# Regrouping TensorE's work within a unit of an attention and feed-forward layer, and moving VectorE steps between units

### What does this kernel compute?

```python
# x: (2, 1024, 256); 16 heads of 16, 8 key-value heads; feed-forward width 1024
mod = (silu(c) @ wmod).reshape(2, 6, 1, -1)
sa, ca, ga, sb, cb, gb = (mod[:, n] for n in range(6))
ga = sign(ga) * maximum(abs(ga), 0.25)          # gb likewise
h = layernorm(x) * (1 + ca) + sa
x = x + ga * attention(h, wq, wk, wv, wo)       # softmax(q k / 4) v, then wo
h = layernorm(x) * (1 + cb) + sb
gate, up = split(h @ ternary_quant(w_gate_up).T)
hidden = silu(gate) * up
x = x + gb * (rms_norm(hidden) @ ternary_quant(w_proj).T)
```

### Which lines change?

In units of AT_TOGETHER both parts of the scores are issued in a row. In feed-forward units the values come next, then gate-up of step s, then project of step s-1, which before came in the unit after its step. ScalarE's tanh stands behind both exponentials. In VectorE's order leave_pj, the three stages of finish and the steps of quantise stand at other units, and one instruction of quantise moves from step 1 to step 2.

```diff
--- before.py
+++ after.py
@@ -365,12 +365,15 @@
         AT_ATTN = (9, 17, 25)
         AT_TOP, AT_BOUNDS = 27, 29
 
-        AT_QUANTISE = ((0, 1, 2, 3, 4), (6, 7, 8, 9, 10), (13, 14, 15, 18, 19))
-        AT_SCALES = (None, 5, 12)
+        AT_QUANTISE = ((0, 1, 2, 3, 4), (6, 8, 10, 11, 12), (14, 15, 16, 18, 19))
+        AT_SCALES = (None, 5, 13)
         AT_W = 20
         AT_FFN = (10, 11, 12, 13, 14, 15, 16, 18, 19, 21, 22, 23, 24, 26, 27, 28)
-        AT_LEAVE = 21
+        AT_TOGETHER = (3, 8, 11, 12, 13, 14, 15, 16, 19, 22, 23, 24, 27, 28)
+        AT_LEAVE = 20
         AT_RMS = (22, 30)
+        AT_FINISH = (26, 27, 28)
+        AT_LAST_PJ = 30
         REST_WEIGHTS, REST_LN2, REST_H2 = 14, 28, 10
         MOD_ATTN, MOD_REST = (0, 1), (2, 5, 3, 4)
         LAG = 2
@@ -706,11 +709,11 @@
                             act.wait_ge(pv_used, i * UNITS + u - RING + 1)
                         act.wait_ge(scores_made, n + 1)
                         nc.scalar.activation(probs[:, u % RING, p], scores_bank(i, u, p)[:], ACT.Exp).then_inc(probs_made, 1)
-                        if p == 0 and ffn and u in AT_FFN:
-                            s = AT_FFN.index(u)
-                            act.wait_ge(gu_made, (i - 1) * STEPS + s + 1)
-                            nc.scalar.activation(tanh_g[:, s % 2, :], gu_ps[:, 0, :], ACT.Tanh,
-                                                 scale=tanh_scale[:]).then_inc(tanh_made, 1)
+                    if ffn and u in AT_FFN:
+                        s = AT_FFN.index(u)
+                        act.wait_ge(gu_made, (i - 1) * STEPS + s + 1)
+                        nc.scalar.activation(tanh_g[:, s % 2, :], gu_ps[:, 0, :], ACT.Tanh,
+                                             scale=tanh_scale[:]).then_inc(tanh_made, 1)
 
 
             act.wait_ge(norms_summed, 2 * BLOCKS)
@@ -1010,21 +1013,28 @@
             def turn(i, ffn, wide):
 
                 for u in range(UNITS):
+                    together = ffn and u in AT_TOGETHER
                     scores(i, u, 0, wide)
-                    if ffn and u in AT_FFN:
-                        gate_up(i, AT_FFN.index(u))
+                    if together:
+                        scores(i, u, 1, wide)
                     if u >= LAG:
                         weigh(i, u - LAG)
                     if u < LAG and ffn:
                         weigh(i - 1, UNITS + u - LAG)
-                    scores(i, u, 1, wide)
+                    if not together:
+                        scores(i, u, 1, wide)
+                    if ffn and u in AT_FFN:
+                        s = AT_FFN.index(u)
+                        gate_up(i, s)
+                        if s:
+                            project(i, s - 1)
                     if ffn:
                         if u in AT_WO:
                             project_attn(i, AT_WO.index(u))
                         if u in AT_H2:
                             turn_normed2(i, AT_H2.index(u))
-                        if u - 1 in AT_FFN:
-                            project(i, AT_FFN.index(u - 1))
+                        if u == AT_LAST_PJ:
+                            project(i, STEPS - 1)
                         if u in AT_RMS:
                             sum_squares(i, AT_RMS.index(u))
                     elif u == AT_TOP:
@@ -1390,8 +1400,8 @@
                     steps.then(v.tensor_scalar(size.bitcast(U16), w.bitcast(U16), MAGNITUDE, None, ALU.bitwise_and))
                 if op == 1:
                     steps.then(v.tensor_tensor(by_group(size), by_group(size), over_group(w_cut[:, r, :]), ALU.is_gt))
+                if op == 2:
                     steps.done(v.tensor_scalar(hat.bitcast(U16), w.bitcast(U16), SIGN, None, ALU.bitwise_and))
-                if op == 2:
                     steps.then(v.tensor_tensor(by_group(size), by_group(size), over_group(w_scale[:, r, :]), ALU.mult))
                 if op == 3:
                     steps.then(v.tensor_tensor(hat.bitcast(U16), hat.bitcast(U16), size.bitcast(U16), ALU.bitwise_or))
@@ -1553,8 +1563,8 @@
                     if u in AT_ATTN and u >= AT_FFN[0]:
                         take_quad(i, AT_ATTN.index(u))
                     if ffn:
-                        if 1 <= u - AT_RMS[0] <= 3:
-                            finish(i, 0, u - AT_RMS[0] - 1)
+                        if u in AT_FINISH:
+                            finish(i, 0, AT_FINISH.index(u))
                         if u == AT_RMS[1]:
                             leave_pj(i, 1)
                         if u == UNITS - 1:
```

### What does the profiler show before the change?

One profiled execution on the slowest core, in us unless ns is written; L12 is line 12 of the kernel. 1 busy time (PEld: TensorE's weight loads), 2 busy tenths in 40 slices (PEclk: granted clock), 3 DMA queues, 4 the chain that ended last, 5 costly groups with the idle time before them and its releaser, 6 DMA issues.

```text
span 433.1 us, 7409 instructions
## 1 busy us (share of the span) xinstructions
PE 400.8 (93%) x2764; PEld 171.4 (40%) x2764; DVE 292.3 (67%) x719; ACT 301.8 (70%) x378; POOL 98.6 (23%) x136
## 2 busy tenths in 40 slices
PE   7999978799999999999999999999999999999883
PEld 7565521113323343343333443333334433357452
DVE  4977689995346757586467575855685758576774
ACT  2446479599988877877888777778887777721440
POOL 3043000000000043234001432340014323400770
PEclk9899989699999999999999999999999999999995
DMA  8934872000000202020200000001000000000001
GB/s 257 351 111 151 249 161 101 0 20 18 2 20 0 55 2 57 2 55 13 93 0 19 2 20 0 20 26 43 2 0 2 3 0 2 26 24 2 1 2 51
DMA packets 17799, 21.23 MB, mean 49 GB/s; under 512 B 2016, under 2 KB 15072, under 8 KB 17760
## 3 DMA queue, kind: packets, MB, share of 16 engines
q1 hardware_dynamic: 16480, 18.62, 14.4%
q0 software_dynamic: 480, 1.57, 1.0%
q10 hardware_dynamic: 800, 0.53, 0.4%
HBM read 13.90 MB, written 6.82 MB: 48 GB/s over the span
## 4 chain that ended last, share of the span: by engine, by line
PE 58%; DVE 22%; ACT 11%; issue 6%; POOL 1%; DMA 1%; DVEq 0%; ACTq 0%; POOLq 0%
PE pv L910 17%; PE scores L897 10%; ACT probs L708 9%; PE ffn L950 7%; PE ffn L964 5%; PE scores L820 4%; DVE w_pos L1497 2%; PE ffn L840 2%; DVE w_neg L1494 2%; PE pv L820 2%; PE scores L1079 2%; DVE w_neg L1216 1%; PE misc L927 1%; DVE pv_squares L1453 1%; PE ffn L927 1%
## 5 line engine op out<-in xcount | busy, mean ns | idle before, releaser
L708 ACT ACTIVATE probs<-scores 128x1024 f32<-128x1024 f32 x235 | 230.6, 1035 | 61.2 <-PE scores L897 60.5
L910 PE MATMUL pv<-probs,v_all 128*32 128x512 f32 x1024 | 139.3, 616 | 4.1 <-DVE pv_squares L1453 3.9
L897 PE MATMUL scores<-q_wide_op,k_wide_op 48*128 48x512 f16 x470 | 89.0, 390 | 5.5 <-ACT probs L708 4.0
L897 PEld LDWEIGHTS scores<-q_wide_op,k_wide_op 48*128 48x128 f16 x470 | 21.5, 93 | 126.1 <-ACT probs L708 101.2
L950 PE MATMUL ffn<-w_stage,w_gu_t 128*128 128x256 f16 x384 | 50.1, 273 | 6.1 <-DVE w_pos L1497 4.5
L1494 DVE SCALAR_TENSOR_TENSOR w_neg<-w_pos,ffn 128x256 f32<-128x256 f32 x48 | 20.2, 421 | 45.0 <-ACT w_pos L712 44.8
L612 POOL TENSOR_TENSOR w_neg<-w_pos 128x256 f32<-128x256 f32 x42 | 27.4, 652 | 93.0 <-DVE w_pos L1497 93.0
L950 PEld LDWEIGHTS ffn<-w_stage,w_gu_t 128*128 128x128 bf16 x384 | 33.7, 97 | 23.4 <-issue 18.3
L609 POOL TENSOR_TENSOR w_neg<-w_pos 128x256 f32<-128x256 f32 x6 | 4.0, 668 | 163.4 <-DVE w_pos L1497 111.7
L1216 DVE TENSOR_TENSOR w_neg<-w_pos,w_neg 128x256 f16<-128x256 f32 x48 | 34.4, 717 | 1.6
L910 PEld LDWEIGHTS pv<-probs,v_all 128*32 128x32 f32 x1024 | 20.5, 108 | 36.4 <-issue 30.9
(11 more groups left out here) (216 smaller groups left out, 450.2 us busy)
## 6 DMA issues: line engine op xcount, KB each, us to landing
q_wide_op<-q_scratch SPq DMA_DIRECT2D x32, 96.0 KB, 2.3
k_wide_op<-k_scratch SPq DMA_DIRECT2D x16, 192.0 KB, 3.6
x_sb<-_attn_hidden_states_dram SPq DMA_DIRECT2D x4, 512.0 KB, 8.5
w_stage<-in_L_ffn_w_gate_up_dram SPq DMA_DIRECT2D x2, 1024.0 KB, 13.5
q_scratch<-probs SPq DMA_DIRECT2D x8, 256.0 KB, 2.6
out_dram<-w_stage POOLq DMA_DIRECT2D x6, 256.0 KB, 2.6
w_bf<-in_L_wmod_dram SPq DMA_DIRECT2D x1, 1024.0 KB, 9.1
q_scratch<-probs SPq DMA_DIRECT2D x8, 128.0 KB, 3.0
```

The costliest lines, as they stand in the source:

```text
L708: nc.scalar.activation(probs[:, u % RING, p], scores_bank(i, u, p)[:], ACT.Exp).then_inc(probs_made, 1)
L897: ins = mm(scores_bank(i, u, p)[:, e, :], k_op[rows, 2 * g + p, kt * P:(kt + 1) * P], q_op[rows, i % 2, 2 * g + p, :], start=True, stop=True)
L910: ins = mm(pv_ps[32 * h:32 * h + 32, :], v_all[:, i // 2, g, kt, h // 2, :], probs[:, u % RING, h // 2, h % 2, :], start=(kt == 0), stop=( ...
```

### How long did it take before?

| what | before |
|---|---|
| median of three runs | 433.24 us (432.74 to 434.52) |
| the profiled execution, its time / span | 434.86 us / 433.1 us |
| TensorE matmul busy | 400.8 us (93%) |
| ScalarE busy | 301.8 us (70%) |
| VectorE busy | 292.3 us (67%) |
| GpSimd busy | 98.6 us (23%) |
| mean granted TensorE clock | 0.971 |
| chain that ended last: PE / DVE / ACT | 58% / 22% / 11% |

### What was predicted before the run?

TensorE was taken to set the pace in blocks 1 to 3 wherever feed-forward steps run. Net gain 1.7 us a block, 5 us in three, and 0.5 us lost: 433.2 - 5 + 0.5 = 428.7 us, range 424.0 to 433.0.

### What happened to the run time?

New time over old: 0.9947, so faster.

The median went from 434.52 us (12 runs, 432.74 to 436.07) to 431.59 us (12 runs, 430.32 to 435.00), 2.9 us or 0.67% less. The ratio over all runs is 0.9947, 0.53% faster, with a 95% interval of 0.9926 to 0.9969; it agrees with the means, 434.48 and 432.25 us. Forecast were 428.7 us from 433.24 us, 4.5 us or 1.05%. Four of the twelve runs after took 434.2 to 435.0 us with a mean granted clock of 0.975, the other eight 430.3 to 431.7 us with 0.983 to 0.984; the profiled execution (430.54 us, span 428.7 us) is of the second kind, and so the two spans differ by more than the medians.

The account below looks back on a forecast made before the run.

Parts of the forecast that it names:

- A joint: Blocks 1 to 3, TensorE: each joint costs about 0.10 us; a feed-forward unit goes from five joints to three.
- Sum of the order: Each of blocks 1 to 3: fewer joints, 0.2 us for each of 12 units, and regrouped units give 1.9 us less.
- its other terms: Units 3 and 8 gain a little; three more feed-forward units hold a project; four light units become ScalarE-bound at about 1.9 us.
- New waits at the quads: Three quads a block: weigh comes sooner while VectorE still splits hidden values; 0.5 us each, 1.5 us a block lost.
- Moving VectorE's newton steps: Behind unit 25: takes away gate-up's 1.03 us wait for VectorE; with small waits 1.3 us a block gained.
- In block 0 the wait moves from quad 0 to quad 1: Block 0: the 3.45 us wait and the slow clock after it move to quad 1; nothing to 1 us lost.
- The way to the other side: Joints do not shrink, as new VectorE waits fill them; block 0 loses 1.5 us; ends at 435.5 us; chance of slower 0.08.

### Why was the prediction right in direction and wrong in size?

The forecast was 428.7 us from 433.24 us, 1.05% faster; measured were 431.59 us against 434.52 us, 0.53% faster by the ratio over all runs. **The main cause of the measured outcome:** regrouping removes about 2.7 us of TensorE's time in each of the three woven blocks, but the values of a quad now wait 3.1 us a block for VectorE's transpose of the quad before; with 1.5 us less waiting at gate-up, 1.7 us of the 2.7 us come back as idle time. A block took 86.46 us before and 85.48 us after, at a granted clock of 1.00 in both, and the three blocks together 2.8 us less. The medians are 2.9 us apart, but the two numbers are not the same quantity: outside these blocks single executions differ by more than that, as said at the end of this part. That the time came out within 3 us of the forecast owes something to luck: two terms missed in opposite directions.

- *A joint, a change between differently tiled groups of matmuls, costs 0.10 us, and a steady unit shrinks from 3.16 to 2.95 us.* Right: the unit measured 2.95 us. With the scores unpaired again in 14 units a block the unit was 3.06 us and a block's occupied time 1.3 us longer, 0.09 us for each of 14 joints; half of that vanished in shorter waits, and the three blocks took 2.1 us more. The Trainium skill, "TensorEngine Tiling (Array Packing)", section "Key Properties", says that a change of tiling mode drains the engine; by that rule fewer changes cost less, and the traces agree, with 0.54 us for a project in front of scores and 0.44 us in front of another 128x128 product.
- *Sum of the order, 1.9 us a block.* Too small by itself. TensorE's waits in the block (those of 0.15 us or more in the timeline between the two transposes of quad 3) were 3.04 us before and 4.73 us after, while the block lost 0.98 us, so its occupied time fell by 2.67 us. Counted from the program, a woven block goes from 122 joints to 92; 2.67 us for 30 of them is 0.09 us each. The forecast sized the twelve steady units, 2.4 us, and gave no sizes for its other terms.
- *New waits at the quads, estimated at 0.5 us each, 1.5 us a block.* **This is the step that failed.** They measured 1.12, 1.00 and 1.00 us, 3.1 us a block, 1.6 us more than forecast; the order's larger saving (2.67 us for 1.9 us) and somewhat less waiting at gate-up (1.5 us for 1.3 us) made up for over half of that, so the block gained 0.98 us instead of 1.7 us. No row stood behind the 0.5 us. Before, a gate-up of 1 us stood between the transpose and the next quad's values; the new order took it away. VectorE reaches the transpose at units 17 and 25 only when the split of the hidden values of the step before is done (transpose at 254.66 us where the values were ready about 253.9 us, then 0.7 us for itself). With the transpose put ahead of the split the two waits fell from 1.00 to 0.43 us and the block from 85.48 to 84.31 us, the kernel to 429.14 us: the split accounts for 0.57 us of each wait, the transpose itself for most of the rest, and none of the 0.57 us was hidden behind ScalarE. The reason given, the split of hidden values, does not hold for the first of the three waits: there no feed-forward step has run yet in the block, and VectorE is late because it splits the feed-forward input (until 231.3 us, the transpose at 231.34 us).
- *Moving VectorE's newton steps, small instructions for the norm's reciprocal square root, is worth 1.3 us a block.* Too large for the old order, far too small for the new one. The wait of 1.03 us fell to 0.21 us, but alone on the old order the move gave 0.49 us a block and 1.5 us in all (432.83 us), as small waits came up in other units. Its real worth lay in something the forecast had not seen: in the new order the old place would have put VectorE's newton steps right ahead of quad 2's transpose, a wait of 3.2 us with a slow clock behind it. The new order without this move took 440.59 us, 1.4% slower than the kernel before, and a block 88.69 us instead of 85.48 us: there the move is worth 3.2 us a block. The two parts had to be counted together.
- *In block 0 the wait moves from quad 0 to quad 1, for nothing to 1 us lost.* Right in where it went and what it cost. The wait of 3.45 us at quad 0 became one of 4.28 us at quad 1, and the block took 68.43 us instead of 68.07 us; this placement alone on the old kernel gave a ratio of 1.0013 (0.9982 to 1.0043). One reading under it was wrong: VectorE was not busy without a break, as the row of its transpose of quad 1, at 93.56 us, shows 0.70 us of waiting for TensorE. It was a matter of VectorE's work in front of quad 1: with 5.3 us less of it there the block fell to 65.12 us and the kernel to 428.27 us.
- *The way to the other side: no shrinking joints, 435.5 us.* The terms of that sentence add to 435.3 us. There are fewer joints, and they paid. Being slower was nearer than that sentence said, though by another way, the wait of 3.2 us above.

What stays open: the spread between executions. In the traces of the eight kernels it lies outside the woven blocks, which repeat to 0.02 us wherever their code is the same. The stretch up to the first exponential took 57.3 to 57.4 us in three traces (granted clock 0.97) and 58.6 to 59.3 us in five (0.94), and the stretch from the last quad 3 to the end 47.6 us in four and 49.2 to 49.5 us in four, old and new orders in both groups. Together that is up to 3.9 us, about the distance between the two groups of runs of the kernel after (430.3 to 431.7 and 434.2 to 435.0 us, mean granted clocks of 0.984 and 0.975). Why an execution falls into one or the other was not shown, and no trace of a longer run of that kernel was taken. Nor was the new order tried with gate-up left in front of the first values of each quad alone.

### What carries over to other kernels?

When a busy engine's schedule is tightened, list every buffer that another engine must free, and write beside each the moment it is wanted and the moment that engine gets to it in its own order; here three transposes a block were done 1.0 to 1.1 us after the next values wanted their bank. The wait in block 0, caused by a fixed amount of VectorE's work, did not go away when the first consumer was let through earlier: 3.45 us at quad 0 became 4.28 us at quad 1, and it shrank only when work itself moved behind quad 1. And parts of a change that touch the same engine's order are not additive: +2.2 and -0.5 us a block alone made -1.0 us together.

### What did the runs show of the hardware?

Neighbouring matmul groups of the same tiling follow each other without the 0.10 us that a change of tiling costs (a project of 0.44 us against 0.54 us); two pairs of 48-row scores took 0.54 us in a row and 0.64 us apart. After a wait of 3.45 us of TensorE in block 0, eight matmuls of the values took 1.93 us instead of 1.06 us: the granted clock was 0.79 of full speed over the 16 us around it, and 1.00 when the wait had gone from there; behind the moved wait it was 0.89. The windows of the kernel before and then of the kernel after (us, then busy time and count of PE, PEld, DVE, ACT and POOL, granted clock, DMA share, GB/s):

```profile
72.00:88.00 16.00, 12.39 (x76) 1.98 (x72) 15.48 (x17) 11.44 (x13) 0.00 (x0) 0.79 0.03 9
88.00:104.00 16.00, 15.19 (x122) 4.07 (x119) 13.07 (x19) 16.00 (x19) 0.00 (x0) 1.00 0.04 13
```

```profile
72.00:88.00 16.00, 14.68 (x112) 3.12 (x108) 15.49 (x17) 16.00 (x19) 0.00 (x0) 1.00 0.07 20
88.00:104.00 16.00, 11.59 (x86) 2.67 (x78) 13.01 (x19) 11.34 (x13) 0.00 (x0) 0.89 0.01 1
```

The engine had stood idle before the clock fell from 2.4 towards 1.2 GHz in both. The same was seen behind every wait for VectorE of 3.2 us or more between 60 and 383 us in the traces: 3.45 to 4.52 us in block 0 of seven kernels, and 3.22 us in a woven block of the new order with the old place of the newton steps (0.79 from 284 to 292 us). The kernels before and after, with waits of at most 1.12 us in the woven blocks, have 1.00 in all of them, and the kernel with 5.3 us of VectorE's work moved behind quad 1, whose longest wait in block 0 was 1.62 us, has 1.00 from 72 to 118 us.
